# A two-layer transformer block with routed experts: a fixed table region per expert, and nine of the w1 copies moved from VectorE to ScalarE

## The chip, the cores and the metric

The kernel runs on one core of a Trainium2 chip. Its time is the device time of one execution in microseconds (us). The engines are TensorE (PE in the profile; PEld is its weight load), VectorE (DVE), ScalarE (ACT), GpSimd (POOL) and SyncE (SP), which only starts transfers here. Each engine works through its own list of instructions in order; semaphores tie the lists together.

## What is computed

A layer norm, single-head attention without a mask over 4 batches of 1024 rows of 128, a residual, a second layer norm, and a feed-forward layer in which each row goes to one of 8 experts:

```
x = x + softmax(q k^T) / sqrt(128) @ v          # q, k, v from layernorm(x); x is 4 x 1024 x 128
n = layernorm(x)
p = softmax(n @ w_router + b_router)             # 8 experts; expert = argmax, weight = max
y = relu(n @ w1[expert] + b1[expert]) @ w2[expert] + b2[expert]   # 128 -> 256 -> 128
x = x + y * weight
```

All inputs and outputs are float32. A row needs its own expert only, so the kernel sorts the rows by expert and multiplies blocks of 128 rows that share one.

## The kernel before

**Attention.** The 4096 rows are 8 groups of 512. Step i works on three groups at once: the logits of group i, the transposes and the mixing with the values of group i-1, and the residual, second norm and routing of group i-2. After step 7 a tail is written out by hand: the attention of group 7, the routing of groups 6 and 7, and the experts' blocks between them.

**Routing.** For each group `router` makes logits, `choose` (DVE) finds the expert, `count` (PE) ranks the rows, and `place_rows` (DVE, lines 606 to 663) turns the ranks into row numbers of a table in DRAM. `scatter_rows` (POOL, line 447) writes the group's rows there with four indirect transfers. The table before has 39 blocks of 128 rows that experts take as they fill up; which expert a block belongs to stands in a column of each row. Because a block may not fill, the whole table is written with pad rows at the start (line 396, two transfers, 5.07 MB).

**Order of the blocks.** Which blocks are full is known in three stages: 13 slots (0 to 12) after group 4, 8 slots (13 to 20) after group 6, and 18 slots (21 to 38) after group 7. `order_blocks` (DVE, line 691) computes the block numbers of a stage; SP writes them to DRAM and reads them back as one row (lines 325 and 328), reads each number into a register and loads that block (line 341) into one of 16 buffers `block_in`.

**A slot.** PE transposes the block (`ps_in`, line 1079), ACT copies it out (`block_T`, line 895). DVE copies the expert's w1 and b1 from `w1_sb` to `block_w1` (line 729; the trace drops digits and calls it block_w). PE multiplies (line 1086, here called *up*), ACT applies relu (`hiddenT`, line 901), PE multiplies by w2 (line 1094, *down*, into the one buffer `ps_down`), DVE adds b2 (`block_y`, line 736), scales and adds the residual (`block_out`, line 739), and POOL scatters the 128 rows to the output (line 456). `moe(a)` on PE is: transpose of slot a, up of slot a-1, down of slot a-2. `moe(a)` on DVE is: w1 copy of slot a, then `block_y` and `block_out` of slot a-2. There are two `block_w1` buffers.

**Order in the tail.** POOL does the output scatters of slots 0 to 4, the row scale of group 7 (`scale_x1`, line 385), slot 5, the four row scatters of group 6, slot 6, those of group 7, and then slots 7 to 38.

Of the kernel before, what the change touches and what calls it, by code (L numbers as in the profile page):

```python
# [33 lines left out]
P = 128  # L34
EPS = 1e-5
ROUTE_STEPS = 20
# [3 lines left out]
def build_layer(nc, x, Wq, Wk, Wv, w_router, b_router, w1, b1, w2, b2, out):  # L40
# [23 lines left out]
    table = nc.dram_tensor("expert_rows", (BLOCKS * P, ROW), F32, kind="Internal").ap()  # L64
    block_order = nc.dram_tensor("block_order", (BLOCKS, 1), I32, kind="Internal").ap()
    table_blocks = table.rearrange("(n p) c -> n p c", p=P)

    with ExitStack() as ctx:
# [33 lines left out]
        steps128 = sb("steps128", [P, T, E])  # L102
# [24 lines left out]
        cap = sb("cap", [P, E])  # L127
        nxt = sb("nxt", [P, E])
        need = sb("need", [P, E])
        over = sb("over", [P, T, E])  # L130
        scan = sb("scan", [P, 4, 2 * E])
        fresh = sb("fresh", [P, E])
        delta = sb("delta", [P, E])
        beyond = sb("beyond", [P, T, E])
        moved = sb("moved", [P, E])
        place = sb("place", [P, T, E])
        place1 = sb("place1", [P, T])
        position = sb("position", [P, 2, T], I32)

        block_number = sb("block_number", [P, BLOCKS])  # L140
        block_end = sb("block_end", [P, BLOCKS])
        slot_number = sb("slot_number", [P, 1])
        numbers = sb("numbers", [P, BLOCKS + 1], I32)
        every = sb("every", [P, BLOCKS])
        open_end = sb("open_end", [P, 2, E])
        allocated = sb("allocated", [P, 2, 1])
        at_end = sb("at_end", [P, BLOCKS, E])
        is_open = sb("is_open", [P, BLOCKS])
        free = sb("free", [P, BLOCKS])
        taken = sb("taken", [P, BLOCKS])  # L150
        taken_now = sb("taken_now", [P, BLOCKS])
        up_to = sb("up_to", [P, BLOCKS])
        turn = sb("turn", [P, BLOCKS])
        matched = sb("matched", [P, BLOCKS])
        order_f = sb("order_f", [P, len(STAGES)])
        order_i = sb("order_i", [P, len(STAGES)], I32)
        order_row = sb("order_row", [1, BLOCKS], I32)
# [3 lines left out]
        block_w1 = [sb(f"block_w1{n}", [P, H + HC])[:, :] for n in range(2)]  # L161
# [66 lines left out]
        order_out = [sem(f"order_out{n}") for n in range(len(STAGES))]  # L228
        order_in = [sem(f"order_in{n}") for n in range(len(STAGES))]
# [5 lines left out]
        b_w1 = sem("b_w1")  # L235
        b_relu = sem("b_relu")
# [30 lines left out]
        POSITION_STEP = 16  # L267
        PICK_STEPS = 6
        CONSTS = 4 + E + T + 1 + 5 + 1 + 5
# [5 lines left out]
        ps_down = ps_s[1][:, G:G + D]  # L275
# [4 lines left out]

        def expert_of(eng, engine, a):

            loaded(eng, a)
            cell = block_in[a % RING][0:1, C_EXPERT:C_EXPERT + 1].bitcast(I32)
            return nc.values_load_multi_w_load_instructions(
                cell, engines=[engine], min_val=0, max_val=E - 1,
                skip_runtime_bounds_check_because="an index among E experts, or an unused row's 0")[1][0]
# [5 lines left out]
        def _(sp):  # L293
# [28 lines left out]
            for n, (r, count) in enumerate(STAGES):  # L322
                lo, hi = FIRST[n], FIRST[n + 1]
                sp.wait_ge(ordered, n + 1)
# [6 lines left out]
                for parity in range(2):  # L331
                    sp.wait_ge(rows_out[parity], 16 + 16 * T * len(range(parity, r + 1, 2)))
# [9 lines left out]
            for n in range(RING):  # L342
                sp.wait_ge(b_out[n], 16 * len(range(n, BLOCKS, RING)))
# [147 lines left out]
        def _(dve):  # L491
# [232 lines left out]
            def moe(a):  # L724
# [7 lines left out]
                if o < 0:  # L732
                    return
# [499 lines left out]
```

## Time and profile before

| | us |
|---|---|
| median of 3 runs | 254.77 (253.88 to 255.82) |
| the profiled execution, its own time | 254.84 |
| its span, first to last instruction | 253.1 |
| PE busy | 227.6 (90%) |
| DVE busy | 174.4 (69%) |
| ACT busy | 131.9 (52%) |
| POOL busy | 102.6 (41%) |
| chain that ended last: PE / DVE / DMA | 77% / 10% / 4% of the span |

The execution lies 1.74 us above its span, and within 0.1 us of the median. PE's busy share is an average: until about 180 us PE hardly ever stands still, from 180 to 206 us it stands still for long pieces and its granted clock falls, and from 206 to 243 us it works through slots 13 to 38. A row of a timeline gives the start, the duration, the engine, the line, the operation and its tiles, and in brackets how long the engine had been idle and who released it.

### The profile page before, as it was taken

Reading aid. Unit: us, or ns where it says so; the run is one execution under the profiler, and the core shown is the slowest. Engines: PE = TensorE matmul, PEld = TensorE weight load, DVE = VectorE, ACT = ScalarE, POOL = GpSimd, SP = SyncE. Lnnn points to the kernel's source line nnn. Section 1 sums busy time; section 2 is a strip of 40 time slices with the busy share of each in tenths; the row PEclk is TensorE's granted clock in tenths of the full one; section 3 lists DMA queues with packets and bytes.
Section 4 is the critical chain, followed back from the end, with each engine's and each line's share of the span. In section 5 each row is a group of like instructions: output and inputs, shape, how many; then the busy total and the mean of one; then the engine's idle time right before and its main releaser. Section 6 shows DMA issues by size and latency. Waiting matters only on the chain.

```text
span 253.1 us, 4844 instructions
## 1 busy us (share of the span) xinstructions
PE 227.6 (90%) x1318; PEld 172.7 (68%) x1318; DVE 174.4 (69%) x664; ACT 131.9 (52%) x312; POOL 102.6 (41%) x166
## 2 busy tenths in 40 slices
PE   6989999999999999999999989999746589999950
PEld 5867666777677767767777657678545568888840
DVE  3376553968977877986876895857688667666640
ACT  2337577368358358557644454664403156666620
POOL 3870020120640550451340350173327678767670
PEclk9999999999999999999999999999976589999996
DMA  4999980010200120210020125421002273764100
GB/s 122 293 340 372 336 206 21 0 43 17 91 22 0 44 84 0 85 42 4 21 105 4 62 65 167 109 85 34 22 0 76 74 202 97 195 193 136 35 3 0
DMA packets 18838, 24.08 MB, mean 95 GB/s; under 512 B 4617, under 2 KB 14092, under 8 KB 18812
## 3 DMA queue, kind: packets, MB, share of 16 engines
q1 hardware_dynamic: 14747, 12.22, 17.7%
q0 software_dynamic: 4064, 11.56, 13.0%
q8 instruction: 11, 0.18, 0.3%
q14 instruction: 16, 0.12, 0.2%
HBM read 10.12 MB, written 12.01 MB: 87 GB/s over the span
## 4 chain that ended last, share of the span: by engine, by line
PE 77%; DVE 10%; DMA 4%; issue 2%; ACT 2%; SPq 1%; POOLq 0%; POOL 0%; DVEq 0%; ACTq 0%
PE ps_u L1027 21%; PE ps_s L1007 17%; PE ps_t L1016 10%; PE ps_s L1094 8%; PE ps_s L1086 7%; PE ps_m L1055 3%; PE ps_s L1079 2%; PE ps_m L1037 2%; PE ps_m L989 2%; PE ps_m L1049 1%; DMA block_in<-expert_rows 1%; DVE neg_max L527 1%; PE ps_s L997 1%; PE ps_m L982 1%; DMA wv_sb<-in_L_attn_Wv 1%
## 5 line engine op out<-in xcount | busy, mean ns | idle before, releaser
L1027 PE MATMUL ps_u<-probsT,values 128*128 128x512 f32 x128 | 65.8, 600 | 1.6 <-ACT probsT L864 1.6
L1007 PE MATMUL ps_s<-keysT,qT 128*128 128x512 f32 x192 | 54.2, 419 | 1.2 <-DVE keysT L518 0.6
L864 ACT COPY probsT<-ps_t 128x512 f32<-128x512 f32 x56 | 31.9, 588 | 37.5 <-PE ps_t L1016 37.4
L447 POOL DMA_INDIRECT expert_rows<-pay,position x32 | 32.3, 1008 | 42.6 <-DVE scan L662 34.0
L456 POOL DMA_INDIRECT out<-block_out,block_in x39 | 38.5, 988 | 24.9 <-DVE block_out L739 20.9
L856 ACT ACTIVATE probs<-ps_s,neg_max 128x1024 f32<-128x1024 f32 x32 | 35.8, 1118 | 21.8 <-DVE neg_max L527 21.6
L527 DVE TENSOR_REDUCE neg_max<-ps_s 128x1 f32<-128x1024 f32 x32 | 39.1, 1223 | 9.4 <-PE ps_s L1007 8.0
L1007 PEld LDWEIGHTS ps_s<-keysT,qT 128*128 128x128 f32 x192 | 34.9, 188 | 13.2 <-issue 4.4
L1016 PEld LDWEIGHTS ps_t<-ident,probs 128*128 128x128 f32 x256 | 30.6, 141 | 12.1 <-issue 6.3
L1016 PE MATMUL ps_t<-ident,probs 128*128 128x128 f32 x256 | 37.2, 273 | 0.0
L901 ACT ACTIVATE hiddenT<-ps_s,block_w 128x128 f32<-128x128 f32 x78 | 24.4, 364 | 17.1 <-PE ps_s L1086 17.0
L1086 PE MATMUL ps_s<-block_T,block_w 128*128 128x128 f32 x156 | 27.7, 304 | 5.6 <-issue 5.0
L1094 PE MATMUL ps_s<-w_sb,hiddenT 128*128 x156 | 28.2, 307 | 1.0 <-DVE block_y L736 0.7
L1086 PEld LDWEIGHTS ps_s<-block_T,block_w 128*128 128x128 f32 x156 | 22.2, 205 | 8.7 <-issue 7.5
L1094 PEld LDWEIGHTS ps_s<-w_sb,hiddenT 128*128 128x128 f32 x156 | 22.1, 205 | 4.8 <-issue 3.8
L1027 PEld LDWEIGHTS ps_u<-probsT,values 128*128 128x128 f32 x128 | 19.9, 190 | 4.4 <-ACT probsT L864 2.4
L736 DVE TENSOR_TENSOR block_y<-ps_s,b_rep 128x128 f32<-128x128 f32 x39 | 11.3, 290 | 16.1 <-PE ps_s L1094 15.9
L729 DVE COPY block_w<-w_sb 128x258 f32 x39 | 12.2, 313 | 6.3 <-issue 2.9
L895 ACT COPY block_T<-ps_s 128x128 f32<-128x128 f32 x39 | 10.4, 266 | 9.7 <-PE ps_s L1079 9.1
L385 POOL TENSOR_TENSOR rstd<-var,minus_half 128x4 f32<-128x4 f32 x8 | 8.5, 1063 | 17.0 <-DVE var L566 17.0
L739 DVE SCALAR_TENSOR_TENSOR block_out<-block_y,block_in 128x128 f32<-128x128 f32 x39 | 13.8, 353 | 1.4
L371 POOL TENSOR_SCALAR rstd<-mv 128x4 f32<-128x4 f32 x8 | 1.9, 239 | 28.3 <-DVE mv L503 28.0
(131 smaller groups left out, 292.4 us busy)
## 6 DMA issues: line engine op xcount, KB each, us to landing
block_in<-expert_rows SPq DMA_DIRECT2D x39, 130.0 KB, 2.3
expert_rows<-pad_rows POOLq DMA_DIRECT2D x1, 2600.0 KB, 20.2
expert_rows<-pad_rows POOLq DMA_DIRECT2D x1, 2470.0 KB
values<-xn SPq DMA_DIRECT2D x8, 256.0 KB, 2.3
w_sb<-in_L_ffn_w SPq DMA_DIRECT2D x1, 1024.0 KB, 19.5
w_sb<-in_L_ffn_w SPq DMA_DIRECT2D x2, 512.0 KB, 18.2
out<-block_out,block_in POOLq DMA_INDIRECT x39, 2.4
x_all<-in_L_attn_x SPq DMA_DIRECT2D x2, 256.0 KB, 2.9
```

What stands on the lines that cost most here:

```text
L447: pool.indirect_dma_start(out=table[:, :], out_offset=bass.IndirectOffsetOnAxis(ap=position[:, s, j:j + 1], axis=0), in_=pay[:, s, j, :], ...
L456: pool.indirect_dma_start(out=out_rows, in_=block_out[a % RING], in_offset=None, out_offset=bass.IndirectOffsetOnAxis(ap=block_in[a % RING ...
L527: dve.tensor_reduce(out=neg_max[:, g % 2, j:j + 1], in_=ps_s[j % 2][:, :], axis=AX.X, op=ALU.max, negate=True).then_inc(max_ready, 1)
L739: dve.scalar_tensor_tensor(block_out[o % RING], block_y[o % 2], rows[:, C_PROB:C_PROB + 1], rows[:, D:2 * D], ALU.mult, ALU.add).then_inc( ...
L856: act.activation(probs_tile(g, j), ps_s[j % 2][:, :], ACT.Exp, bias=neg_max[:, g % 2, j:j + 1], accum_out=row_sum[:, g % 2, j:j + 1]).then ...
L864: act.copy(probsT[:, c % 2, :], ps_t[c % 2][:, :]).then_inc(pT_copied[c % 2], 1)
L901: last = act.activation(hiddenT[h % 2][:, c * P:(c + 1) * P], ps_up(h)[:, c * P:(c + 1) * P], ACT.Relu, bias=block_w1[h % 2][:, H + c:H + ...
L1007: last = pe.matmul(ps_s[j % 2][:, h * G:(h + 1) * G], qT[:, g % 2, qh, j * P:(j + 1) * P], keysT[:, kh, at:at + G], start=(n == 0), stop=( ...
L1016: last = pe.transpose(ps_t[c % 2][:, j * P:(j + 1) * P], probs_tile(p, j)[:, c * P:(c + 1) * P], ident[:, :])
L1027: pe.matmul(ps_u[:, :], values[:, c, :], probsT[:, c % 2, :], start=(c == 0), stop=(c == KC - 1)).then_inc(mixed, 1)
L1086: last = pe.matmul(ps_up(h)[:, c * P:(c + 1) * P], block_w1[h % 2][:, c * P:(c + 1) * P], block_T[h % 2], start=True, stop=True)
L1094: last = pe.matmul(ps_down, hiddenT[d % 2][:, c * P:(c + 1) * P], w2_sb[:, bass.ds(expert_at[d], 1), c, :].rearrange("p a d -> p (a d)"), ...
```

## The change

Four things change together.

1. **The table.** Each expert has a region of 33 blocks (4224 rows) of its own. `place_rows` has 5 instructions where it had 20. The table isn't filled with pads at the start; when all rows are placed, DVE writes the experts' end positions (`tell_base`) and SP writes 128 pad rows behind the end of each region, eight transfers. A row has 258 columns where it had 260; the expert's number is no longer in it.
2. **The order.** `order_blocks` computes block number and expert of each slot on one partition, and every engine reads them from the tile `order` into its registers. The way through DRAM is gone.
3. **The w1 copies.** There are four `block_w1` buffers. DVE makes the copies of slots 0 to 3 at the end of step 7, ACT those of slots 4 to 12 (`weights_of`), DVE those of slots 13 to 38.
4. **The tail's order.** It is written anew on all engines, and *down* goes round three PSUM banks from slot 6 on. ACT takes over the one copy of `probsT` that DVE made in the tail.

```
-    ROW = 2 * D + 4
-    C_PROB, C_TOKEN, C_EXPERT = 2 * D, 2 * D + 1, 2 * D + 2
+    ROW = 2 * D + 2
+    C_PROB, C_TOKEN = 2 * D, 2 * D + 1
+    REGION = B * N + P
+    PER_REGION = REGION // P
+    UNUSED = E * PER_REGION
-    RING = 16
+    RING, W1_RING = 16, 4
...
-        ps_down = ps_s[1][:, G:G + D]
+        LATE = 6
+        ACT_FROM, ACT_TO = W1_RING, FIRST[1]
+        def ps_down(d):
+            return (ps_s[1][:, G:G + D], ps_t[1][:, 0:D], ps_u[:, 0:D])[d % 3 if d >= LATE else 0]
@@ SP
+            for n, (r, _) in enumerate(STAGES):
+                if r == LAST:
+                    sp.wait_ge(pads_out, 16 * E)
+                    sp.wait_ge(unused_out, 16)
                 for parity in range(2):
+                    sp.wait_ge(rows_out[parity], 16 * T * len(range(parity, r + 1, 2)))
+                for a in range(FIRST[n], FIRST[n + 1]):
+                    which = listed(sp, mybir.EngineType.SP, 0, a, UNUSED)
...
                     sp.dma_start(block_in[a % RING], rows).then_inc(b_in[a % RING], 16)
+                if n == 0:
+                    sp.wait_ge(base_known, 1)
+                    for e in range(E):
+                        at = nc.values_load_multi_w_load_instructions(base_i[0:1, e:e + 1], engines=[mybir.EngineType.SP])
+                        sp.dma_start(table[bass.ds(at, P), :], pad_rows[:, :]).then_inc(pads_out, 16)
@@ POOL
-            for n, (lo, hi) in enumerate(((0, BLOCKS // 2), (BLOCKS // 2, BLOCKS))):
-                pool.dma_start(table_columns[:, lo:hi, :],
-                             pad_rows[:, :].unsqueeze(1).to_broadcast([P, hi - lo, ROW])).then_inc(rows_out[n], 16)
+            pool.dma_start(table_blocks[UNUSED, :, :], pad_rows[:, :]).then_inc(unused_out, 16)
...
             scale_x1(LAST - 1)
-            scatter_outputs(0, 5)
+            scatter_outputs(0, 3)
             number_rows(LAST - 1)
+            scatter_outputs(3, 4)
+            scatter_rows(LAST - 1)
             scale_x1(LAST)
-            scatter_outputs(5, 6)
-            scatter_rows(LAST - 1)
-            scatter_outputs(6, 7)
             number_rows(LAST)
+            scatter_outputs(4, 7)
             scatter_rows(LAST)
             scatter_outputs(7, BLOCKS)
@@ DVE
+            def place_rows(r):
+                s, at = r % 2, ROUTE_STEPS * r
+                dve.wait_ge(counts_ready, r + 1)
+                wait(dve, route, at)
+                tt(place[:, :, :], counts[:, 0:T, :], base[:, :].unsqueeze(1).to_broadcast([P, T, E]), ALU.add)\
+                    .then_inc(route, 1)
...
+            def weights_of(a):
+                expert_at[a] = expert_of(dve, mybir.EngineType.DVE, a)
+                wait(dve, b_relu, a - W1_RING + 1)
+                dve.tensor_copy(block_w1[a % W1_RING], w1_sb[:, bass.ds(expert_at[a], 1), :].rearrange("p a h -> p (a h)"))\
+                   .then_inc(b_w1, 1)
...
-            for a in range(11, BLOCKS + 2):
-                moe(a)
+            output_of(11)
+            weights_of(13)
+            output_of(12)
+            for a in range(14, BLOCKS):
+                weights_of(a)
+                output_of(a - 1)
+            output_of(BLOCKS - 1)
@@ ACT
+            def weights_of(a):
+                expert = expert_of(act, mybir.EngineType.Activation, a)
+                act.wait_ge(b_relu, a - W1_RING + 1)
+                act.copy(block_w1[a % W1_RING], w1_sb[:, bass.ds(expert, 1), :].rearrange("p a h -> p (a h)"))\
+                   .then_inc(b_w1_act, 1)
@@ PE, the end of its list
-            for a in range(9, BLOCKS + 2):
+            moe(12)
+            up(12)
+            down(11)
+            down(12)
+            rows_in(13)
+            rows_in(14)
+            up(13)
+            for a in range(15, BLOCKS):
                 moe(a)
+            up(BLOCKS - 1)
+            down(BLOCKS - 2)
+            down(BLOCKS - 1)
```

Three places of the instruction lists, before and after. `block_w1` with its buffer number is printed as block_w10 to block_w13; the numbers behind ps_s, block_y, block_out and block_in are buffers too, and for slots 10 to 15 the number of block_out and block_in is the slot's.

The first place is the DVE list before, from the w1 copy of slot 12 on:

```order
L729 COPY block_w10<-w1_sb 128x258
L736 ISA [waits b_down]
L736 TENSOR_TENSOR block_y0<-ps_s1,b2_rep 128x128
L739 SCALAR_TENSOR_TENSOR block_out10<-block_y0,block_in10 128x128 [waits b_biased]
L285 TENSOR_LOAD block_in13 [waits b_in13]
L729 ISA [waits b_relu]
L729 COPY block_w11<-w1_sb 128x258
L736 ISA [waits b_down]
L736 TENSOR_TENSOR block_y1<-ps_s1,b2_rep 128x128
L739 SCALAR_TENSOR_TENSOR block_out11<-block_y1,block_in11 128x128 [waits b_biased]
```

And the DVE list now, from the output of slot 12 on (block_w12 and block_w13 are the copies of slots 14 and 15):

```order
L717 SCALAR_TENSOR_TENSOR block_out12<-block_y0,block_in12 128x128 [waits b_biased]
L294 TENSOR_LOAD order [waits ordered]
L705 ISA [waits b_relu]
L705 COPY block_w12<-w1_sb 128x258
L714 ISA [waits b_down]
L714 TENSOR_TENSOR block_y1<-ps_t1,b2_rep 128x128
L717 SCALAR_TENSOR_TENSOR block_out13<-block_y1,block_in13 128x128 [waits b_biased]
L294 TENSOR_LOAD order [waits ordered]
L705 ISA [waits b_relu]
L705 COPY block_w13<-w1_sb 128x258
```

Before, the copy of slot 13 stood ahead of the output of slot 11; now the copy of slot 15 stands behind the output of slot 13 and just ahead of that of slot 14. The copy's lead over the output behind it is one slot, where it was two.

The second place is PE's list now at the same slots: up of slot 14, down of slot 13, the transpose of slot 16 (block_in0), up of slot 15, down of slot 14. PE's order of transpose, up and down within a slot is the same as before.

```order
L1102 MATMUL ps_s0<-block_T0,block_w12 128x128 [waits b_relu,b_w1,b_xT]
L1102 MATMUL ps_s0<-block_T0,block_w12 128x128
L1112 ISA [waits b_biased,b_relu]
L1112 MATMUL ps_t1<-w2_sb,hiddenT1 128x128
L1112 ISA
L1112 MATMUL ps_t1<-w2_sb,hiddenT1 128x128
L1090 MATMUL ps_s0<-ident,block_in0 128x128 [waits b_xT,b_in0]
L294 TENSOR_LOAD order [waits ordered]
L1102 MATMUL ps_s1<-block_T1,block_w13 128x128 [waits b_relu,b_w1,b_xT]
L1102 MATMUL ps_s1<-block_T1,block_w13 128x128
L1112 ISA [waits b_biased,b_relu]
L1112 MATMUL ps_u<-w2_sb,hiddenT0 128x128
```

Up waits for the copy (b_w1), and down stands behind up; what moved is the bank that down writes.

The third place is SP's list between the loads of slots 12 and 13, before:

```order
L341 DMA block_in12<-expert_rows 128x260
L325 DMA block_order<-order_i 8x1 [waits ordered]
L328 DMA order_row<-block_order 1x8 [waits order_out1]
L334 TENSOR_LOAD order_row [waits rows_out1,rows_out0,order_in1]
L341 ISA
L341 DMA block_in13<-expert_rows 128x260
```

And SP's list now, from the last of the eight pad writes on; the first of them waits for base_known and stands behind the load of slot 12:

```order
L351 TENSOR_LOAD base_i
L355 ISA
L355 DMA expert_rows<-pad_rows 128x258
L294 TENSOR_LOAD order [waits ordered,rows_out1,rows_out0]
L347 ISA
L347 DMA block_in13<-expert_rows 128x258
```

The two small transfers are gone, and eight groups of three instructions stand in their place.

## Rows read from the trace of the kernel before

**Rows 1.** Windows: stretch, length, busy PE, PEld, DVE, ACT, POOL, granted clock, DMA, GB/s.

```profile
180.00:189.00 9.00, 4.30 (x41) 3.86 (x40) 8.10 (x47) 1.82 (x6) 2.45 (x4) 0.89 0.02 8
189.00:206.00 17.00, 11.03 (x64) 9.86 (x65) 12.57 (x62) 4.76 (x17) 12.34 (x14) 0.66 0.31 96
```

**Rows 2.** Everything on block_in: PE's transposes, first and last start; landing of its loads.

```profile
L1079 PE MATMUL ps_s<-ident,block_in x39: 272/299/454, 161.5 to 240.5; 128*128 128x128 f32 x39
...
DMA to landing us min/median/max: 2.1/2.3/3.7
```

**Rows 3.** The chain that ended last, 135 to 215 us: start, duration, what.

```profile
198.52 1.14 DMA block_order<-order_i
...
201.87 3.73 DMA block_in<-expert_rows
205.65 0.33 PE ps_s L1079
```

**Rows 4.** Timeline, 223 to 227 us: one slot of the steady stretch.

```profile
225.27 0.29 DVE L736 TENSOR_TENSOR block_y<-ps_s,b_rep 128x128 f32<-128x128 f32 x1 [0.39 <-PE ps_s L1094]
...
225.60 0.35 DVE L739 SCALAR_TENSOR_TENSOR block_out<-block_y,block_in 128x128 f32<-128x128 f32 x1
...
225.81 0.71 PE L1094 MATMUL ps_s<-w_sb,hiddenT 128*128 x4
...
226.06 0.30 DVE L729 COPY block_w<-w_sb 128x258 f32 x1
...
226.66 0.29 DVE L736 TENSOR_TENSOR block_y<-ps_s,b_rep 128x128 f32<-128x128 f32 x1 [0.30 <-PE ps_s L1094]
```

**Rows 5.** Timeline of POOL: two output scatters in a row, and the last one.

```profile
215.46 0.97 POOL L456 DMA_INDIRECT out<-block_out,block_in  x1 [0.30 <-issue]
216.74 0.97 POOL L456 DMA_INDIRECT out<-block_out,block_in  x1 [0.30 <-issue]
...
245.87 0.97 POOL L456 DMA_INDIRECT out<-block_out,block_in  x1 [0.46 <-DVE block_out L739]
```

**Rows 6.** Timeline, 168.5 to 172.6 us: up, down and block_y, PE at the high clock.

```profile
169.67 0.61 PE L1086 MATMUL ps_s<-block_T,block_w 128*128 128x128 f32 x4
...
170.12 0.61 PE L1094 MATMUL ps_s<-w_sb,hiddenT 128*128 x4
...
170.88 0.29 DVE L736 TENSOR_TENSOR block_y<-ps_s,b_rep 128x128 f32<-128x128 f32 x1 [1.21 <-PE ps_s L1094]
```

**Rows 7.** Timeline, 198.7 to 204.9 us: copy, up, down, block_y at the low clock.

```profile
198.81 0.30 DVE L729 COPY block_w<-w_sb 128x258 f32 x1 [0.32 <-issue]
...
199.21 1.19 PE L1086 MATMUL ps_s<-block_T,block_w 128*128 128x128 f32 x4 [5.04 <-issue]
...
200.20 1.06 PE L1094 MATMUL ps_s<-w_sb,hiddenT 128*128 x4
...
201.40 0.29 DVE L736 TENSOR_TENSOR block_y<-ps_s,b_rep 128x128 f32<-128x128 f32 x1 [1.30 <-PE ps_s L1094]
```

**Rows 8.** Timeline of PE, 0 to 12 us: the warming transposes.

```profile
6.03 3.84 PE L997 MATMUL ps_s<-ident 128*128 128x128 f32 x18
...
10.15 1.26 PE L997 MATMUL ps_s<-ident 128*128 128x128 f32 x10
```

**Rows 9.** Queue of SP, 150 to 152.2 us: two block loads in a row.

```profile
150.67 0.39 SPq L341 DMA_DIRECT2D block_in<-expert_rows  x1
151.54 0.37 SPq L341 DMA_DIRECT2D block_in<-expert_rows  x1
```

**Rows 10.** The chain that ended last, 135 to 215 us: end of step 6.

```profile
139.42 0.15 DVE need L624
...
142.11 0.13 DVE position L655
...
145.88 1.24 DVE neg_max L527
...
147.24 0.91 issue
```

More of the change, by code:

```diff
@@ L126, in build_layer @@
         counts = sb("counts", [P, T + 1, E])
[L127 to L135, printed above, removed]
+        base = sb("base", [P, E])
         place = sb("place", [P, T, E])
         place1 = sb("place1", [P, T])
+        base_i = sb("base_i", [P, E], I32)
@@ new lines, in build_layer @@
+        region_block = sb("region_block", [P, E])
+        slot = sb("slot", [P, BLOCKS])
+        one_each = sb("one_each", [P, E])
+        base_then = sb("base_then", [P, E])
+        reached = sb("reached", [1, E, whole])
+        ready = sb("ready", [1, E])
+        taken = sb("taken", [1, E])
+        upto = sb("upto", [1, E + 1])
+        first_id = sb("first_id", [1, E])
+        past = sb("past", [1, BLOCKS, E + 1])
+        inside = sb("inside", [1, BLOCKS, E])
+        slot_id = sb("slot_id", [1, BLOCKS, E])
@@ L227, in build_layer @@
         ordered = sem("ordered")
-        order_out = [sem(f"order_out{n}") for n in range(len(STAGES))]
-        order_in = [sem(f"order_in{n}") for n in range(len(STAGES))]
+        base_known = sem("base_known")
+        pads_out = sem("pads_out")
+        unused_out = sem("unused_out")
         rows_out = [sem(f"rows_out{n}") for n in range(2)]
@@ new lines, in rows_in, with up @@
+            def rows_in(a):
+                loaded(pe, a)
+                wait(pe, b_xT, a)
+                pe.transpose(ps_in, block_in[a % RING][:, 0:D], ident[:, :]).then_inc(b_x_psum, 1)
+                expert_at[a] = expert_of(pe, mybir.EngineType.PE, a)
+            def up(h):
+                pe.wait_ge(b_xT, h + 1)
+                if ACT_FROM <= h < ACT_TO:
+                    pe.wait_ge(b_w1_act, h + 1 - ACT_FROM)
+                else:
+                    pe.wait_ge(b_w1, h + 1 - (ACT_TO - ACT_FROM if h >= ACT_TO else 0))
+                wait(pe, b_relu, h - 1)
+                for c in range(HC):
+                    last = pe.matmul(ps_up(h)[:, c * P:(c + 1) * P], block_w1[h % W1_RING][:, c * P:(c + 1) * P],
+                                     block_T[h % 2], start=True, stop=True)
+                last.then_inc(b_up, 1)
@@ new lines, in down @@
+            def down(d):
+                pe.wait_ge(b_relu, d + 1)
+                if last_in_same_bank(d) is not None:
+                    wait(pe, b_biased, last_in_same_bank(d) + 1)
+                for c in range(HC):
+                    last = pe.matmul(ps_down(d), hiddenT[d % 2][:, c * P:(c + 1) * P],
+                                     w2_sb[:, bass.ds(expert_at[d], 1), c, :].rearrange("p a d -> p (a d)"),
+                                     start=(c == 0), stop=(c == HC - 1))
+                last.then_inc(b_down, 1)
@@ L1101, in _ @@
+            def moe(a):
+                rows_in(a)
+                up(a - 1)
+                down(a - 2)
             pe.wait_ge(ident_ready, 2)
@@ L1190, in _ @@
             moe(4)
+            router(LAST - 1)
             transposes(LAST, 6)
             mix(LAST, 5)
-            transpose_xn2(LAST - 1)
             moe(5)
-            router(LAST - 1)
+            count(LAST - 1)
             transposes(LAST, 7)
```

429 lines of the change are left out of this document (185 added, 244 removed).

## The prediction

> **What bounds the kernel now.** I read the page's slices first, then the windows of the tail, then the chain of waits, then timelines of the places that the chain goes through. Until 180 us the chain is PE's own work almost throughout; the reader is to see one gap there, at the end of step 6, where DVE's routing and ordering keep a row maximum back [rows 10]. From 180 to 206 us PE is busy 4.30 of 9 and 11.03 of 17 us, and its granted clock falls to 1.2 GHz for most of it [rows 1]. The chain runs through routing, `order_blocks`, two small transfers and the load of slot 13 [rows 3]. From 205.65 us on, 25 further transposes follow until 240.5 [rows 2, 3]: 34.8 / 25 = 1.39 us per slot. Its cause is the single `ps_down`: down, `block_y`, next down. Between the two `block_y` of rows 4 lie 1.39 us, and the next down starts 0.25 us behind the end of `block_y`. So three things count: when PE can take slot 13 (T13, now 205.65), the period per slot, and the clock. The last output scatter starts at 245.87 [rows 5]; I take what follows it as unchanged.
>
> **The period, first by what it was made for.** Three banks for down take `ps_down` out of that loop. The next limit would be POOL: 1.28 us per slot when it waits for nothing [rows 5].
>
> **The period by the new order.** This decides the case. On DVE the copy of slot d+2 now stands behind `block_y` and `block_out` of slot d. On PE up of slot d+2 waits for that copy, and down of slot d+1 stands behind that up. `block_y` of d+1 then waits for down of d+1. That closes a ring through both engines once per slot, with nothing in it that overlaps. Before, the copy stood two slots ahead of the output, so such a ring served two slots a turn. The four buffers don't help: they let the copy be made early, but the order doesn't make it early. Nor do the three banks. The ring has six pieces:
>
> - down starts, then `block_y` starts: 170.12 to 170.88, 0.76 us at 2.4 GHz [rows 6]; 200.20 to 201.40, 1.20 us at 1.2 GHz [rows 7].
> - `block_y` to `block_out`, start to start: 0.33 us [rows 4].
> - `block_out` to the copy, start to start: 0.46 us [rows 4]; the register load lies in it.
> - the copy: 0.30 us [rows 4].
> - the copy's end to up's start: 199.11 to 199.21, 0.10 us [rows 7]. At the high clock no row shows it tight; between 0.10 and 0.20, I take 0.17.
> - up starts, then down starts: 0.45 us at 2.4 GHz [rows 6], 0.99 us at 1.2 GHz [rows 7].
>
> Sums: 2.47 us at 2.4 GHz and 3.38 us at 1.2 GHz, where it was 1.39. The ring holds from the output of slot 13 to that of slot 37, 24 turns: 59.3 or 81.1 us. Slot 38's down follows without a copy, so its scatter is one POOL period, 1.3 us, behind.
>
> The Trainium skill, "TensorE: Matmul & The Clock Gate", section "Architectural detail: the array is 16× 32×32, not 1× 128×128", calls VectorE's queue strictly first in, first out. By it the copy can't overtake a waiting `block_y`, which gives the ring; a reordering queue would give the 1.28. The trace agrees: the copy at 198.81 started only when the ordering ahead of it was done.
>
> **T13.** Stage 1's list was known at 198.5 [rows 3]. What moves it:
>
> - The gap in step 6. Placing took from 139.42 to the position at 142.11 [rows 10], over some 13 dependent steps; four remain at about 0.2 us, so 1.8 us goes, and 0.4 us of state upkeep behind it. The ordering has about as many dependent steps as before (14 of small rows) and I take it as equal; its two largest have 256 elements per partition where they had 312. `neg_max` at 145.88 comes earlier and the idle time of 0.91 us before PE's mixing [rows 10] goes: -1.1 us, with a little beside it. The four copies at the end of step 7 lie beside PE's transposes.
> - The shorter placing of group 7: -2.2 us.
> - POOL now has the four row scatters of group 6 (4 x 1.28 = 5.1 us at the pace of rows 5) ahead of the row scale of group 7, and they wait for slot 3's output. The scale starts some 2 us later than before, and with it norm, router and choice of group 7: +2.1 us. The bounds are 0, if the scatters are through when the variance is ready, and 5.1.
> - DVE does slot 7's output ahead of the placing and slot 8's ahead of the ordering, where it did the like before with a copy beside it: +0.7 us.
>
> Together -0.5: the list is known at 198.0. Until the load there were two trips through DRAM, 201.87 - 198.52 = 3.35 us [rows 3]. Now `base_known` comes 0.4 us behind the list, and then SP has 0.7 us to its first register and issue and eight pad writes ahead of slot 13's load. Two block loads lie 0.87 us apart [rows 9], and a pad write has the same three instructions; over a run of them it is nearer 0.85: 6.8 us. The load lands after 2.1 to 3.73 us [rows 2, 3]; it now has 1 MB of pad writes before it and few row scatters beside it, so 3.0. T13 = 198.0 + 0.4 + 0.7 + 6.8 + 3.0 = 208.9; its bounds are 205.7 (the trips' saving and a fast landing pay for the pads) and 213.
>
> **From T13 to slot 13's scatter.** Loads 0.87 us apart, two transposes, up 13, transpose, up 14, down 13, then output: about 4.4 us at the high clock and 5.2 at the low.
>
> **Edits that cost nothing.** The 5 MB of pads at the start: no step of PE's chain there waits for them, and their absence gives nothing. ACT's nine copies (0.30 us each on DVE [rows 4], at most some 0.4 on ACT) lie in ACT's idle time, which is 48% of the span; without that cover each would hold back a `probsT`. Rows of 258 instead of 260 columns: nothing.
>
> **The clock in the ring.** PE works some 1.0 us of 2.47 at the high clock, or 1.9 of 3.38 at the low. It comes out of 9 us of idling, so it starts at 1.2 GHz. What lifts it? The 18 transposes at 6.03 took 3.84 us, 0.21 each, still at the low level after earlier work with gaps; only the ones behind that unbroken run, at 10.15, took 0.13 [rows 8]. The ring has a gap of over a microsecond in every turn, and only the first three or four microseconds behind T13 are dense. I hold the low level for the likelier, but not by much.
>
> The Trainium skill, same page, "What's actually happening", says the default is the throttled state and activity releases it, and under "HAM oscillation — how this bites in real kernels" it tells of a kernel whose short bursts between waits kept falling back. By the first the burst could lift the clock, by the second the ring would lose it again. Rows 8 agree with the first.
>
> **The cases.** All against the profiled execution, 254.84 us with the last scatter at 245.87; the median is 254.77.
>
> - *Forecast, ring at 1.2 GHz, 0.55:* 208.9 + 5.2 + 81.1 + 1.3 = 296.5, 50.6 us later: 305.5 us.
> - *Rival 1, ring at 2.4 GHz, 0.38:* 208.9 + 4.4 + 59.3 + 1.3 = 273.9, 28.0 later: 282.9 us. For it speaks the dense start; against it the gaps. Executions could differ in this, and a clock that rises and falls again lies between.
> - *Rival 2, no ring, not slower, 0.04:* if the copies run ahead of the outputs far enough, POOL's 1.28 us is the period: 208.9 + 4.4 + 25 x 1.28 = 245.3, so 254.3 us. The point from which it decides is a lead of the copy of two slots, when a turn of 2.47 serves two. Against it stands the order on DVE, one copy between two outputs.
> - *Something else in between or beyond, 0.03.*
>
> The likeliest case's own range is 300 to 311: 24 turns with 0.15 us of error and T13 with 3. To leave out no more than 2 in 10 the range must take in rival 1: 279 to 311. About 1% is what can be told from no change here. Faster by over 1% would need rival 2 and a T13 below 206.5: 0.01. Within 1%: 0.03. Slower: 0.96.
>
> **What would show it.** In the changed kernel's profile PE should be busy about half of the time from 209 us on, each up released by DVE's copy; `block_y` should follow itself by 3.4 us (2.5 in rival 1, 1.3 in rival 2), with POOL idle two thirds of each period. The granted clock of that stretch tells forecast from rival 1. Eight pad writes about 0.85 us apart should stand on SP's queue ahead of slot 13's load, and the idle piece at 148 us should be gone. I am wrong if `block_y` in the last stretch doesn't wait for a down that has just waited for a copy.

## The result and the profile after

The changed kernel takes 305.6 us (305.33 to 306.44, 4 runs) where the kernel before took 254.32 us beside it (253.61 to 255.82): a ratio of 1.201 (95%: 1.195 to 1.208), so 51 us slower. The profiled execution took 305.6 us, with a span of 303.9.

From its page: the span in 40 slices of 7.6 us, and two groups of instructions (busy time and mean | idle time just before them, and what ended it).

```profile
POOL 3720201153152440602306257372223222322231
PEclk9999999999999999999999997955555555555555
L466 POOL DMA_INDIRECT out<-block_out,block_in x39 | 38.4, 984 | 75.6 <-DVE block_out L717 73.0
L1102 PE MATMUL ps_s<-block_T,block_w 128*128 128x128 f32 x156 | 39.9, 402 | 27.5 <-ACT block_T L876 26.0
```

Up to slice 24 the clock is nearly full; from slice 27 on it stands at 0.5, the lower of its two levels (1.2 GHz), to the end, and from slice 28 on POOL is busy two or three tenths, but for the last slice. POOL waits 73 us for `block_out`, and PE waits 26 us ahead of up. The windows show the same (columns as in rows 1, which are the stretch before):

```profile
190.00:209.00 19.00, 5.73 (x46) 4.44 (x45) 13.43 (x61) 2.75 (x11) 10.04 (x10) 0.70 0.41 124
209.00:215.00 6.00, 4.58 (x18) 3.95 (x19) 0.94 (x3) 2.06 (x8) 0.95 (x1) 0.50 0.56 160
240.00:270.00 30.00, 19.86 (x81) 16.58 (x80) 8.47 (x27) 7.61 (x26) 8.82 (x9) 0.50 0.10 28
```

In 30 us of the last stretch PE is busy 19.86, DVE 8.47 and POOL 8.82: none of them sets the period alone. The timeline of one turn shows what does. It answers to rows 4:

```profile
250.43 0.29 DVE L714 TENSOR_TENSOR block_y<-ps_s,b_rep 128x128 f32<-128x128 f32 x1 [2.29 <-PE ps_s L1112]
250.76 0.35 DVE L717 SCALAR_TENSOR_TENSOR block_out<-block_y,block_in 128x128 f32<-128x128 f32 x1
251.22 0.30 DVE L705 COPY block_w<-w_sb 128x258 f32 x1
251.39 0.98 POOL L466 DMA_INDIRECT out<-block_out,block_in  x1 [2.41 <-DVE block_out L717]
251.62 1.19 PE L1102 MATMUL ps_s<-block_T,block_w 128*128 128x128 f32 x4 [1.13 <-ACT block_T L876]
252.61 1.06 PE L1112 MATMUL ps_t<-w_sb,hiddenT 128*128 x4
253.82 0.29 DVE L714 TENSOR_TENSOR block_y<-ps_t,b_rep 128x128 f32<-128x128 f32 x1 [2.29 <-PE ps_t L1112]
```

Read it as a circle: `block_y` waits for down, the copy stands behind `block_out`, up starts 0.10 us after the copy's end (251.52), down follows up, and the next `block_y` comes 3.39 us after the first. DVE is idle 2.29 us of that, POOL 2.41, PE 1.13. The releaser printed for up is `block_T`, but that copy had ended at 250.80, long before; the instruction that ended 0.10 us earlier is DVE's w1 copy. Whoever believes the 26 us in the group above looks at the wrong engine: run 1 below moves nothing but that copy.

The place where PE takes slot 13, from the timeline and from the chain of waits (start, us, what), answers to rows 3:

```profile
197.35 0.16 DVE L693 CAST order<-order_f 1x16 int32<-1x16 f32 x1
...
198.32 0.37 SPq L355
...
204.46 0.33 SPq L355
204.91 0.26 SPq L294
205.35 2.94 DMA block_in<-expert_rows
208.34 0.49 PE ps_s L1090
```

The list is known at 197.51, eight pad writes are issued from 198.32 to 204.46, the load of slot 13 at 205.35, and PE has it at 208.34.

### The profile page after: what moved, and what is told of

Read it like the earlier page. It is cut to its first block, busy times and chain, and to the rows that moved or that the text cites. A ratio compares the mean times of both kernels' runs of the same rounds, so it can differ in the third digit from the quotient of the medians.

```text
span 303.9 us, 4741 instructions
## 1 busy us (share of the span) xinstructions
PE 247.1 (81%) x1318; PEld 189.3 (62%) x1318; DVE 159.9 (53%) x551; ACT 135.5 (45%) x322; POOL 98.9 (33%) x154
## 4 chain that ended last, share of the span: by engine, by line
PE 76%; issue 8%; DVE 4%; ACT 3%; SPq 3%; DMA 2%; POOLq 0%; POOL 0%; DVEq 0%
PE ps_u L1039 19%; PE ps_s L1019 15%; PE ps_s L1102 12%; PE ps_t L1028 9%; PE ps_s L1112 4%; PE ps_t L1112 3%; PE ps_s L1090 2%; PE ps_u L1112 2%; ACT block_T L876 2%; PE ps_m L1067 2%; PE ps_m L1049 2%; PE ps_m L1001 2%; PE ps_s L1009 1%; PE ps_m L1061 1%; SPq L355 1%
## 5 line engine op out<-in xcount | busy, mean ns | idle before, releaser
L1102 PE MATMUL ps_s<-block_T,block_w 128*128 128x128 f32 x156 | 39.9, 402 | 27.5 <-ACT block_T L876 26.0
L1102 PEld LDWEIGHTS ps_s<-block_T,block_w 128*128 128x128 f32 x156 | 31.9, 286 | 38.6 <-ACT block_T L876 34.6
L846 ACT COPY probsT<-ps_t 128x512 f32<-128x512 f32 x57 | 32.6, 588 | 37.0 <-PE ps_t L1028 37.0
L1090 PE MATMUL ps_s<-ident,block_in 128*128 128x128 f32 x39 | 14.9, 383 | 8.9 <-DMA block_in<-expert_rows 8.5
L1112 PE MATMUL ps_s<-w_sb,hiddenT 128*128 x68 | 15.3, 367 | 6.5 <-DVE block_y L714 6.5
L1112 PEld LDWEIGHTS ps_s<-w_sb,hiddenT 128*128 128x128 f32 x68 | 13.4, 274 | 7.0 <-issue 7.0
L714 DVE TENSOR_TENSOR block_y<-ps_t,b_rep 128x128 f32<-128x128 f32 x11 | 3.2, 292 | 25.5 <-PE ps_t L1112 25.1
L714 DVE TENSOR_TENSOR block_y<-ps_s,b_rep 128x128 f32<-128x128 f32 x17 | 5.0, 291 | 21.9 <-PE ps_s L1112 21.4
L1090 PEld LDWEIGHTS ps_s<-ident,block_in 128*128 128x128 f32 x39 | 7.9, 202 | 10.9 <-DMA block_in<-expert_rows 9.5
```

The source lines that it names most:

```text
L846: act.copy(probsT[:, c % 2, :], ps_t[c % 2][:, :]).then_inc(pT_copied[c % 2], 1)
L1090: pe.transpose(ps_in, block_in[a % RING][:, 0:D], ident[:, :]).then_inc(b_x_psum, 1)
L1102: last = pe.matmul(ps_up(h)[:, c * P:(c + 1) * P], block_w1[h % W1_RING][:, c * P:(c + 1) * P], block_T[h % 2], start=True, stop=True)
L1112: last = pe.matmul(ps_down(d), hiddenT[d % 2][:, c * P:(c + 1) * P], w2_sb[:, bass.ds(expert_at[d], 1), c, :].rearrange("p a d -> p (a d)" ...
```

## The experiments

Twelve kernels ran, with the kernel before beside each. The starts of POOL's scatters of slot 13 and of slot 37 are the marks used below: their distance is 24 turns.

**1. The copy two outputs ahead again, nothing else.**

```
             output_of(11)
             weights_of(13)
+            weights_of(14)
             output_of(12)
-            for a in range(14, BLOCKS):
+            for a in range(15, BLOCKS):
                 weights_of(a)
-                output_of(a - 1)
+                output_of(a - 2)
+            output_of(BLOCKS - 2)
             output_of(BLOCKS - 1)
```

> The changed kernel with VectorE's order alone edited: the copy of slot 14 goes ahead of the output of slot 12, and from there on the copy stands two outputs ahead, as it did before the change. Theory (the order made the ring): nothing runs once per slot through both engines any more, POOL's scatters set the period at about 1.28 us, slot 13 can be taken at about 208.3 as in the changed kernel, and the time is 254 us (251 to 258), 50 us less than the changed kernel. Rival 1 (the pads and the loads are the cause, 0.85 us an issue, with rows that land late): the period stays well above 1.3 us. Rival 2 (three banks or the four buffers cost something by themselves, contention of their writes): period above 1.39 us, time above 258.

Measured 255.84 us, ratio 1.001 (0.998 to 1.005) to the kernel before. Windows of its trace, and two scatters of its timeline:

```profile
209.00:212.00 3.00, 2.96 (x14) 2.82 (x14) 0.00 (x0) 1.56 (x6) 0.00 (x0) 0.50 0.57 157
212.00:215.00 3.00, 3.00 (x21) 2.88 (x20) 1.63 (x6) 1.67 (x7) 0.98 (x1) 0.74 0.59 139
215.00:218.00 3.00, 2.60 (x21) 2.31 (x20) 2.30 (x8) 2.12 (x8) 2.28 (x3) 1.00 0.65 174
```
```profile
213.50 0.98 POOL L466 DMA_INDIRECT out<-block_out,block_in  x1 [6.48 <-DVE block_out L717]
245.81 0.97 POOL L466 DMA_INDIRECT out<-block_out,block_in  x1 [0.30 <-issue]
```

Slots 13 to 38 take 32.3 us, 1.29 each, the last scatter with no wait ahead of it. The whole 50 us hang on which of two DVE instructions comes first. PE comes out of the same idle time at 1.2 GHz, but with work without gaps it is granted 1.00 from 215 us on. All the rest of the change together is worth nothing measurable: slot 13's scatter starts 1.9 us later than before (211.63 there), and 1.29 instead of 1.37 per slot gives it back (by the same marks the kernel before takes 34.24 / 25).

**2. The ring kept, its gap on PE filled.**

```
+            pe.wait_ge(counts_ready, GROUPS)
             for a in range(15, BLOCKS):
-                moe(a)
+                rows_in(a)
+                keep_warm(6, ps_m)
+                up(a - 1)
+                down(a - 2)
```

> The changed kernel with six extra 128x128 transposes of the identity, into a bank that nobody reads, on PE between the transpose of slot a and up of slot a-1, from slot 15 on. They lie in PE's idle time ahead of up. VectorE's order, and so the ring, is untouched. Theory (the ring, its two PE pieces stretched by a granted clock of 0.50): the granted clock rises to 1.00, the period falls from 3.38 to about 2.47 us and the time to 283 us (280 to 287). If the fill doesn't lift the clock: 305 us, or more by what of the fill doesn't fit into the gap. Rival (the period has nothing to do with PE's speed: VectorE or a semaphore's round trip sets it): the clock rises and the time stays at 305.

The wait for `counts_ready` in front of the loop has long been met when PE comes there. Measured 284.12 us. Its windows, and one turn of its timeline:

```profile
209.00:215.00 6.00, 5.52 (x24) 4.99 (x25) 0.08 (x1) 1.93 (x7) 0.00 (x0) 0.50 0.57 158
240.00:260.00 20.00, 15.36 (x124) 13.57 (x121) 7.70 (x26) 6.56 (x24) 7.85 (x8) 1.00 0.11 31
```
```profile
228.98 0.61 PE L1112 MATMUL ps_t<-w_sb,hiddenT 128*128 x4
229.54 0.82 PE L1009 MATMUL ps_m<-ident 128*128 128x128 f32 x6
229.74 0.29 DVE L714 TENSOR_TENSOR block_y<-ps_t,b_rep 128x128 f32<-128x128 f32 x1 [1.38 <-PE ps_t L1112]
230.07 0.35 DVE L717 SCALAR_TENSOR_TENSOR block_out<-block_y,block_in 128x128 f32<-128x128 f32 x1
230.55 0.30 DVE L705 COPY block_w<-w_sb 128x258 f32 x1
230.94 0.68 PE L1102 MATMUL ps_s<-block_T,block_w 128*128 128x128 f32 x4 [0.58 <-issue]
231.46 0.61 PE L1112 MATMUL ps_u<-w_sb,hiddenT 128*128 x4
```

Six matmuls per slot that nobody reads make the kernel 21.5 us faster than the changed kernel, though slot 13's scatter comes 1.8 us later (215.87 for 214.05). Slot 37's starts at 275.30: 2.48 us a turn. So of the 2.0 us by which a turn had grown over 1.39, 0.9 is the clock and 1.1 the ring. This is rival 1 of the prediction, made on purpose.

**3. The kernel before, with the copy one output later.**

```
-            for a in range(11, BLOCKS + 2):
...
+            for a in range(11, 14):
                 moe(a)
+            output_of(12)
+            for a in range(14, BLOCKS):
+                weights_of(a)
+                output_of(a - 1)
+            output_of(BLOCKS - 1)
```

> The kernel before, with VectorE's order alone edited from slot 13 on: the copy of slot a now stands behind the output of slot a-2 instead of the output of slot a-3, so one output ahead of its use instead of two. Still two buffers, one bank for down, the old table and the two trips through DRAM. Theory: this line alone makes the ring; slot 13 is still taken at 205.65, the period is 3.4 us at a granted clock of 0.50 or 2.5 at 1.00; with 24 turns that is 302 or 280 us. Rival (the slowdown needs the new table, the pads or the four buffers): the time stays within 2 us of 254.5.

Measured 303.76 us. It enters its ring at the high clock, so the timeline shows it at both levels:

```profile
209.16 0.29 DVE L835 TENSOR_TENSOR block_y<-ps_s,b_rep 128x128 f32<-128x128 f32 x1 [0.71 <-PE ps_s L1114]
210.35 0.68 PE L1106 MATMUL ps_s<-block_T,block_w 128*128 128x128 f32 x4 [1.13 <-DVE block_w L829]
211.63 0.29 DVE L835 TENSOR_TENSOR block_y<-ps_s,b_rep 128x128 f32<-128x128 f32 x1 [1.38 <-PE ps_s L1114]
215.01 0.29 DVE L835 TENSOR_TENSOR block_y<-ps_s,b_rep 128x128 f32<-128x128 f32 x1 [2.29 <-PE ps_s L1114]
```
```profile
208.00:211.00 3.00, 1.87 (x15) 1.48 (x14) 1.36 (x5) 1.02 (x4) 2.26 (x3) 1.00 0.59 170
211.00:214.00 3.00, 1.77 (x11) 1.60 (x10) 0.94 (x3) 0.82 (x3) 1.95 (x2) 0.69 0.32 94
214.00:217.00 3.00, 1.87 (x10) 1.50 (x9) 0.94 (x3) 0.89 (x3) 0.98 (x1) 0.50 0.11 33
```

The first turn, up to 211.63, takes 2.47 us at a granted clock of 1.00, and the profile names the copy, `block_w`, as what up waited for. The second takes 3.38: its up, at 212.82, already runs at 0.50. Of new table, pads, buffers and banks nothing is needed for the slowdown; the order alone makes it, and the ring loses the high clock even where it has it.

**4. The kernel before, with three banks for down.** Its `ps_down` becomes the function of the changed kernel, and down waits for the output three slots back.

> The kernel before with one part of the change alone: down goes to three PSUM banks in turn from slot 6 on. Theory: the loop of down, block_y and next down over one bank set the 1.39 us per slot; without it POOL's 1.28 us is the period, 25 x 0.11 = 2.8 us less: 252 us (251 to 253.5). Rival (the 1.39 us has another cause, VectorE's order or PE's own work): the time stays at 254.5 to 255.5 us.

Measured 252.48 us, ratio 0.989 (0.985 to 0.993). The scatter of slot 38 starts at 243.20 (245.87 before [rows 5]), that of slot 13 at 211.15: 32.05 / 25 = 1.28. Of the 2.67 us by which the last scatter is earlier, 2.2 come from the period, 1.28 for 1.37, and 0.5 lie ahead of slot 13. This part of the change does what it was made for, and the period is now POOL's own.

**5. The changed kernel with the pads behind stage 1's loads.**

```
-                if n == 0:
+                if n == 1:
                     sp.wait_ge(base_known, 1)
```

> The changed kernel with the eight pad writes issued behind the loads of stage 1 instead of ahead of them, on the same queue. Theory: slot 13 is taken some 7 us earlier (201.4 instead of 208.3), the ring with its period of 3.38 us is as it was, and all of the 7 us reaches the end: 298.5 us (296.5 to 301). Rival (the pads are hidden, or the load of slot 13 waits for the row scatters of group 6 that end later anyway): less than 2 us is gained, 304 us or more.

Measured 301.25 us: 4.4 us gained, between theory and rival. Its timeline:

```profile
200.51 0.48 PE L1090 MATMUL ps_s<-ident,block_in 128*128 128x128 f32 x1 [0.26 <-DMA block_in<-expert_rows]
203.27 0.17 DVE L693 CAST order<-order_f 1x36 int32<-1x36 f32 x1
204.67 0.48 DVE L705 COPY block_w<-w_sb 128x258 f32 x1 [0.24 <-issue]
205.25 1.19 PE L1102 MATMUL ps_s<-block_T,block_w 128*128 128x128 f32 x4 [3.10 <-DVE block_w L705]
```

Slot 13 comes 7.8 us earlier (200.51 for 208.34), but its up waits for a copy that stands on DVE behind the third ordering. The pads had covered that.

**6. The same, with the copy of slot 13 ahead of the third ordering.** `weights_of(13)` moves from behind `order_blocks(2)` to behind `output_of(9)`.

> The changed kernel, its ring kept, with the pad writes behind the loads of stage 1 and the copy of slot 13 ahead of the third ordering. Theory: the pads cost 7 to 8 us in the changed kernel, but when they alone are moved, 3 to 4 us of it stays hidden behind the third ordering, which the copy of slot 13 waits for. Slot 13's up then starts at about 201.5 instead of 205.25; its output doesn't come before the end of the ordering at 203.7, so the ring is entered 1.5 to 4 us earlier than with the pads moved alone: 298 us (297 to 300). Rival (that ordering costs nothing on the path): 301 us, as with the pads moved alone.

Measured 299.44 us. Slot 13's scatter starts at 214.05 in the changed kernel, at 209.67 in run 5 and at 207.88 here, and the ring's 24 turns take 81.4, 81.6 and 81.6 us. So 4.4 and 6.2 us earlier in the scatter, and 4.4 and 6.2 us less in the median. The rest of the pads' 7.8 us is still behind the ordering: slot 13's output waits for down 13, which stands behind up 14, and the copy of slot 14 (204.06 in this trace) still comes behind the ordering.

**7. No ring, pads behind, copies of 13 and 14 ahead of the third ordering.** The tail of DVE becomes `output_of(9)`, `weights_of(13)`, `output_of(10)`, `weights_of(14)`, `order_blocks(2)`, `output_of(11)`, and so on with a lead of two.

> The changed kernel with three edits together: VectorE's copy two outputs ahead again (as in the first run), the pad writes behind the loads of stage 1, and the copies of slots 13 and 14 ahead of the third ordering instead of behind it. In the run with the pads moved alone, slot 13 was transposed at 200.51, but its up waited until 205.25 for a copy behind the third ordering. Theory: up 13 now starts at about 201.3, PE keeps ahead of POOL, and POOL works without a pause from the row scatters of group 7 at 194.5 on: 4 + 32 scatters at 1.28 us, the last one starting at 239.3, where before it was 245.87; time 248.3 us (247 to 250). Rival (the loads of slots 21 on, now behind the pads, arrive too late and open a gap in POOL's work): 250 to 253 us. Rival 2 (nothing before POOL mattered): 254 us.

Measured 252.93 us, ratio 0.992 (0.988 to 0.995): the rival's time, 4.6 us above the theory's. Its chain of waits, and its timeline at the pause of POOL:

```profile
210.66 2.34 DMA expert_rows<-pad_rows
213.54 2.05 DMA block_in<-expert_rows
```
```profile
215.64 0.33 PE L1092 MATMUL ps_s<-ident,block_in 128*128 128x128 f32 x1 [1.76 <-DMA block_in<-expert_rows]
217.31 0.42 PE L1092 MATMUL ps_s<-ident,block_in 128*128 128x128 f32 x1
217.66 0.29 DVE L714 TENSOR_TENSOR block_y<-ps_t,b_rep 128x128 f32<-128x128 f32 x1 [2.54 <-PE ps_t L1114]
218.62 0.97 POOL L466 DMA_INDIRECT out<-block_out,block_in  x1 [2.45 <-DVE block_out L717]
```

The loads of stage 2 wait until the pads have landed (213.0), slot 21's transpose waits for its load, and down of slot 19 stands behind that transpose: the output of a slot that was long ready comes 2.1 us late. The clock had fallen again, too (0.42 us for a transpose).

**8. POOL's work moved forward, on top of run 7.** `scatter_rows(LAST - 1)` and `scale_x1(LAST)` go ahead of the output of slot 3, the output of slot 7 ahead of `scatter_rows(LAST)`, and four pad writes go out while SP waits for the list.

> The kernel of the run before this one, with the work ahead of POOL's last stretch moved as well: POOL scatters the rows of group 6 ahead of the output of slot 3, so the row scale of group 7 comes 1.4 us earlier; it scatters the output of slot 7 in its idle time ahead of the rows of group 7; the base of the regions is copied for SP right behind the placing, so that four of the pad writes go out while SP waits for the list and four behind the loads of stage 1. Theory: the row scatters of group 7 start at about 193 instead of 194.5, one output scatter fewer lies behind them, the last one starts at about 236.5 and the time is 245.5 us (244 to 248). Rival (PE's low clock at 200 to 210 us, or a late load, starves POOL for some microseconds): 248 to 251 us.

Measured 250.82 us, ratio 0.981 (0.974 to 0.988); the size lies at the rival's. The earlier row scale did nothing. Rows of its timeline, the row scale and the choice of group 7:

```profile
183.01 1.05 POOL L399 TENSOR_TENSOR rstd<-var,minus_half 128x4 f32<-128x4 f32 x1 [0.21 <-DVE var L572]
190.25 0.19 DVE L587 TENSOR_TENSOR logit<-ps_m,br_rep 128x32 f32<-128x32 f32 x1 [3.06 <-PE ps_m L1072]
```

In the changed kernel these stand at 184.19 and 190.08: the scale comes 1.2 us earlier and the choice no earlier. PE's own list holds it: in the changed kernel down waits for `block_y` until 183.40 (2.89 us idle; until 183.50 here), the clock falls, and the transposes for the router, at 187.64 (187.72 here), stand behind three downs, two transposes of blocks and two ups.

Where the gain lies can be read from POOL's scatters. Slot 13's starts at 208.57, 1.06 us later than in run 7 (207.51); slot 19's at 217.43 where it was 218.62, with 0.30 us of idle time ahead of it where it was 2.45. With four of the pads out early, the loads of stage 2 start at 211.77 instead of 213.54. So by the trace it is the earlier pads that gain the time. The lead of the output scatter that moved ahead of group 7's rows is gone by slot 11 (206.01), for which POOL stands idle 2.70 us. None of the three edits was tried alone.

**9. The output of slot 11 ahead of the third ordering, on top of run 8.**

> The kernel that scattered earlier on POOL, with the output of slot 11 ahead of the third ordering on VectorE instead of behind it. In that run POOL stood idle from 203.3 to 206.0 us for this output, whose down had run at 194.80, and twice for 0.7 us until 212.3, while PE worked at a granted clock of 0.50. Theory: the first gap shrinks from 2.7 us to about 1, and the time from 250.8 to 249.3 us (248.5 to 250). Rival (the output moved ahead delays the third ordering, and PE at its low clock can't feed POOL any sooner, so the gap only moves behind slot 12 or 13): 250.8 us.

Measured 249.91 us, ratio 0.982 (0.975 to 0.990): it can't be told from run 8. The last scatter starts at 241.02 where it was 241.83, 0.8 us where the time was to fall by 1.5; POOL's idle time of 2.7 us became one of 2.3 a slot later.

**10. The same, with PE kept busy from 195 to 201 us.** `keep_warm(26, ps_m)` ahead of `down(12)` and `keep_warm(14, ps_m)` behind it.

> The kernel of the run before this one, with 26 transposes of the identity on PE between down of slot 11 and down of slot 12, and 14 more ahead of the transpose of slot 13; their result isn't read. They lie in the idle time of 195.5 to 201.5 us, behind which the granted clock had fallen to 0.50 until about 211. Theory (the low clock there starves POOL): the granted clock stays at 1.00 from 195 us on, slot 13 goes from its transpose to its output in 4.4 us instead of 5.7, POOL's pauses behind 203 us vanish but for one of about 1 us, and the time is 247 us (246 to 248.5). Rival (POOL waits for the loads or for VectorE's ordering, not for PE's speed): within 0.5 us of the run before.

Measured 250.54 us. A window of run 9 and the same of this one:

```profile
203.00:212.00 9.00, 8.59 (x51) 7.73 (x51) 6.74 (x27) 4.87 (x19) 5.13 (x6) 0.73 0.55 169
```
```profile
203.00:212.00 9.00, 7.14 (x54) 6.17 (x55) 6.86 (x27) 5.05 (x19) 5.45 (x6) 1.00 0.55 165
```

The clock rose from 0.73 to 1.00 and POOL's last scatter moved by 0.28 us. The time is that of run 9 within the spread of the two: the rival holds. POOL's pause of 2.25 us for slot 12 is still there. Where PE isn't waited for, its clock was worth nothing; in run 2 the same means was worth 21 us.

**11 and 12. Four of the pad writes on ACT's queue,** on top of runs 9 and 10.

> The kernel with the output of slot 11 ahead of the third ordering, and the four pad writes that SP made behind the loads of stage 1 moved to ScalarE's queue, ahead of its copy of slot 13, where ScalarE has nothing to do from 195 to 202 us. In that kernel the first load of stage 2 waited until about 211 us for the last pad writes to land, the transpose of slot 21 waited for it, and down of slot 19 stands behind that transpose on PE: POOL paused 0.4 to 1.2 us there. Theory: all pads have landed by 202 us, stage 2's loads start at about 206, the pauses at slot 19 and behind it go, and the time falls from 249.9 to 249.2 us (248.5 to 249.6). Rival (slot 21's load isn't what holds slot 19, or ScalarE's writes delay slot 13): 249.9 us or more.

> The same move of four pad writes to ScalarE's queue in the kernel whose PE is kept busy from 195 to 201 us. There POOL paused 1.2 us ahead of slot 19. Theory: that pause goes, the pause of 2.25 us ahead of slot 12 (VectorE's third ordering) stays; the last scatter starts at 239.5 instead of 240.74 and the time is 249.0 us (248.2 to 249.6), some 0.3 us below the same kernel without the transposes of the identity. Rival (other slots take the pause over): 250.3 us, as without the move.

Measured 251.03 and 251.97 us, no gain. What was aimed at happened: both traces have no pause at slot 19 any more. But now all eight writes go out within 3.4 us, just ahead of the loads. The chain of run 11 shows the load of slot 13, and the window beside it the DMA engines' busy share (last but one column), 0.96:

```profile
199.23 5.58 DMA block_in<-expert_rows
```
```profile
195.00:205.00 10.00, 2.07 (x9) 1.60 (x9) 7.56 (x34) 0.00 (x0) 7.68 (x8) 0.66 0.96 241
```

Slot 13 is taken at 204.85, where it was 202.28. The load of slot 13 took 2.94 us with the pads at 0.88 us from each other (the changed kernel, share 0.50 in that window), 2.8 and 3.6 us behind four of them (runs 8 and 9), and 5.58 us behind eight close together. The run changes two things at once, how many writes lie ahead of that load and how many queues issue them; which of them made it late isn't shown.

## Why the prediction was right, point by point

**The ring** was right in mechanism and in each piece. Down to `block_y` 1.21 (forecast 1.20), `block_y` to `block_out` 0.33 (0.33), to the copy 0.46 (0.46), the copy 0.30 (0.30), to up 0.10 (0.10), up to down 0.99 (0.99): 3.39 against 3.38. From slot 13's scatter to slot 37's it is 81.38 us against 81.1. Run 1 shows it by taking it away, run 3 by building it into the kernel before. That four buffers and three banks don't help is shown too: the ring of run 3 with two buffers and one bank has the same 3.38.

**The period at the high clock** was right as a sum, 2.48 against 2.47, by two errors that cancel: the copy's end to up was 0.09 (230.85 to 230.94) where I took 0.17, and up to down 0.52 where I took 0.45. The turn at the high clock in run 3 has the same two, 0.09 and 0.52. The total alone would not have shown it; the rows do.

**The clock** was the step held with least confidence (0.55 to 0.38), and the forecast's side was right. The changed kernel and that of run 2 both come to slot 13 at a granted clock of 0.50. In run 2 PE was busy 5.52 of the next 6 us, and the clock rose; in the changed kernel it was busy 4.58 of them, and the clock stayed. Run 3 shows that a rise would hardly have mattered: its ring began at 1.00 and had lost it in its second turn. Rows 8 had pointed that way. The Trainium skill, "TensorE: Matmul & The Clock Gate", section "HAM oscillation — how this bites in real kernels", tells of short bursts between waits that keep falling back; run 3's windows, 1.00, 0.69, 0.50, show the fall, though not a rise after it. The waits that the page draws there are transfers of 3 to 5 us; in run 3 PE stood still 1.13 and 1.23 us ahead of its first two ups.

**T13** was 208.34 against 208.9. The list was known at 197.51 instead of 198.0, 1.0 us earlier than before (198.49) where 0.5 was forecast. Three stretches make it up: the variance of group 7 was ready 0.8 us earlier (182.56 for 183.35; the gap's term was 1.1), from there to the choice it took 1.45 us longer (7.52 for 6.07; 2.1 forecast), and from the choice to the list 1.6 us less (7.43 for 9.07; 1.5 forecast). From the list to the load's issue it is 7.84 us, forecast 7.9: the pads lie 0.88 apart (6.14 / 7) and not 0.85. The landing took 2.94 (3.0).

**One term inside had the wrong cause:** the row scatters of group 6 ahead of group 7's scale, +2.1. The scale did come late, 184.19 with the variance ready at 182.56, but only 0.63 us later than before (183.56), and run 8 took 1.2 us away and the choice came no earlier. I followed POOL and left out what PE had queued ahead of the router. The choice came 0.66 us later than before (190.08 for 189.42) with PE's wait for `block_y` and the low clock behind it on the way; that these made the whole of it was not tried. The other terms of the list were not tried one by one.

**T13 to slot 13's scatter** took 5.71 us (5.2), all of it at the low clock: 3.45 to down 13 (211.79), behind three transposes, up 13 and up 14, then 1.31 to `block_y` and 0.95 to the scatter. The prediction lists these pieces but not their sizes, so which of them was short can't be said. The last scatter came at 296.70 against 296.5. That it is so near is in part luck: 0.56 too much in T13 stands against 0.51 too little here and 0.28 in the ring.

**The edits costed at nothing.** The 5 MB of pads at the start are gone from the trace (20 MB moved in all, 24 before), and PE's busy tenths read 9 from 20 to about 170 us on both profile pages, but for one 8 at 148 us before; that idle piece is gone (PE busy 9.00 of 9 us from 141 to 150, where it was 7.92). Run 1 bounds everything but the order together: 0.998 to 1.005. That is a balance and not a row of zeros, since the three banks alone gave 2.9 us (run 4) and the pads ahead of slot 13 take some back. ACT's nine copies (0.41 us each) and the narrower rows were not tried alone; that each costs nothing stays argued.

**The pads' cover.** The sum treated the eight pad writes as wholly on the path. In the changed kernel they are; but taken away they give 4.4 us of 7.8, since the third ordering ends next (runs 5 and 6). It didn't touch the forecast, and would have misled whoever used that term to estimate the repair.

**Would-be signs.** Four came: `block_y` 3.39 apart, POOL idle 2.41 of 3.39 us, the pads ahead of slot 13's load, the idle piece gone. Two came otherwise. The profile names ACT's `block_T` and not DVE's copy ahead of up; only the times, and run 1, show the copy. And PE was busy two thirds of the ring (19.86 of 30 us) and not half; the ring's text itself had 1.9 of 3.38, 56%. Up and down alone take 2.05 us of a turn (251.62 to 253.67), and the transpose adds 0.21 behind them.

## What to carry to other kernels

Where two engines feed each other, write the order of both beside each other and count how many items a turn of the ring serves; more buffers allow a lead, only the order makes it. A ring with idle time on TensorE pays twice, first by its own length and then by the clock that the gaps lose, and filling the gaps with unread work gave back only the second part (run 2). Before a serial piece is moved away, look for what runs beneath it: here a DVE ordering, then the loads behind a late barrier, then the pads' own transfers each took over the end of the wait.

## What the runs showed of the hardware

- The same ring ran at 2.47 us with a granted clock of 1.00 and at 3.38 with 0.50 in one execution (run 3), and no work was added or left out between. PE had stood still for 1.13 and 1.23 us when the clock was down.
- In run 10 the granted clock of a stretch of 9 us was 1.00 where it was 0.73 in run 9, with no gain that could be measured.
- A load of 129 KB took 2.94 us behind eight writes of 129 KB each issued 0.88 us apart, and 5.58 us behind eight issued within 3.4 us from two queues. The 16 DMA engines were busy 0.50 and 0.96 of the 10 us around it.
- The releaser named for a wait on two semaphores was `block_T`, done 0.8 us before, in 23 ups of the ring; in run 3 one turn at the high clock names the copy, `block_w`, for the same wait.
